# DLRM tower with complex attention: the first tile's softmax on ScalarE, the border between the halves, and the units of the second half put in another order

## The chip, the cores and the metric

The kernel runs on one core of a Trainium2 chip. The metric is the time of one execution on the device in microseconds (us). TensorE is PE, VectorE the DVE, ScalarE ACT, GpSimd POOL, and SyncE SP, which here only issues DMAs.

## The reference, cut to what matters

```python
e = stack([tbl_0[ids[:, 0]], ..., tbl_3[ids[:, 3]]], axis=1)      # strength, (1024, 4, 4)
sr, si = enc_r(x), enc_i(x)          # x (1024, 2048): two-layer encoders -> (1024, N=4, D=512)
ar = qr·kr + qi·ki ; ai = qi·kr - qr·ki        # 8 heads, over the 4 states
w = softmax(sqrt(ar**2 + ai**2 + 1e-8) * HD**-0.5)
attn_r, attn_i = (w @ vr) @ Wo_r.T, (w @ vi) @ Wo_i.T
R = attn_r @ int_Wr - attn_i @ int_Wi ; I = attn_r @ int_Wi + attn_i @ int_Wr     # per state n
phase = arctan2(Ii*Rj - Ri*Ij, Ri*Rj + Ii*Ij)  # states i, j
f = cos(phase) * strength[..., None]
sup_r, sup_i = einsum('bijd,bjd->bd', f, R), einsum('bijd,bjd->bd', f, I)
out = gelu(layernorm(|(sup / norm) measured by meas_M| @ post_W.T))
h = relu(concat([out of all strength rows, x]) @ W_top1 + b_top1); h = relu(h @ W_top2 + b_top2)
y = h @ W_top3                                  # (1024, 1)
```

Both encoders, the attention and the mixing belong to `_L0_rec_ref`; the interference (`phase`, `f`, `sup`) and all behind it close the kernel.

## The kernel before

Every engine has a program of its own, an order written out by hand, with semaphores between the programs; nothing is scheduled by a planner. All matrix products are done in float32 by three matmuls: each operand is split into a high part (ACT writes it, `w_hi`, `a_hi`) and a low part, the rest (the DVE writes it for activations, `a_lo`; the low parts of weights come back from memory as `w_lo`).

The rows of the mini-batch are worked in two halves. The steps of the encoders come first, then a dense block of 24 items (`JOINT`, the first layer of the top network on x), then for each half four **streams**, one for each state n, then the tail. A stream on PE is six products of 48 matmuls: `attn` real and imaginary through `Wo` (cn0, cn1), the mixing of the two with `int_Wr` and `int_Wi` (cn2 and cn3, each used twice). The input of a stream is `at_in`, two chunks (c0, c1) read from the attention output in memory (`att`) and turned on PE (`turn_att`, 16 transposes for each). The turn of c0 of the next stream stands in the middle of the last product of a stream, and waits until the DVE's `real_out` has emptied the bank; c1 is turned in the middle of cn0. In the first stream of half 1, (1,0), both chunks are turned ahead of cn0. Behind each chunk ACT makes the high part (`turned_high`) and the DVE the low part (`turned_low`); behind cn0 and cn1 likewise `turned_product(c)` and `product_low(1, n, c)`. PE wants `product_low(1, n, 0)` for the third product and `product_low(1, n, 1)` for the fourth, the second use of cn2.

R and I leave the banks through `rstage` (ACT copies, then the DVE's `real_out`) and are stored to `ri` (`store_ri` on SP).

While half 0 streams, the DVE scores and softmaxes the heads of half 1 and makes, with POOL, their attention outputs: `own_out` and `late_out` on SP store them to `att`. `at_load(1, 0)` on ACT reads `at_in` for half 1, behind waits for all of those stores. In the dense block ACT's `dense_highs` makes the high parts of the items and is interrupted for the softmax of the first tile (`score_roots(BT)`, `score_exps(BT)`).

While half 1 streams, the interference of half 0 is done in eight **units** k (two for each state or tile index n, f being half of the columns). A unit is: `unit_load` (SP, `rl` from `ri`), `unit_squares` (ACT), `square_sum` (POOL), `unit_roots` (ACT), `zeros` and `unit_vectors` (DVE), `mask_pairs` (POOL), `cosines` and `weights` (DVE), and `finish` (POOL: weigh R and I by `ww`, then add up to `sup`). Two units are done in each stream; unit 2n's `product_low`s lie between these steps on the DVE, in program order. At the very end PE turns `sup` (`turn_sup`), which waits for the last `finish`.

## Time and profile before

| | |
|---|---|
| runs of before | 3094.55, 3096.82, 3103.08 us; median 3096.82 |
| profiled execution | 3094.3 us, its span 3092.5 us |
| busy, share of the span | PE 2906.9 us (94%), DVE 1455.9 (47%), ACT 949.7 (31%), POOL 1439.0 (47%) |
| half 0 streams | 2138 to 2441.8 us |
| half 1 streams | 2472.5 to 2773.7 us |
| tail | from the turn of `sup` at 2788.0 to the end |

The span is the profiled part of one execution; the rest of its time lies around it. Start times are counted from the start of the span. A row of the timeline gives start, duration, engine, line of the kernel, operation, what is written and read, and how many; in square brackets stands how long the engine had been idle ahead of it and what released it.

### The profile page before, as it was taken

To read this page: it belongs to the slowest core of one execution; us is meant where nothing else is said; L and a number is where in the kernel's file an instruction comes from. 1 tells how busy PE (TensorE), PEld (TensorE's weight loads), DVE (VectorE), ACT (ScalarE), POOL (GpSimd) and SP (SyncE) were. 2 spreads that over 40 slices of the span, in tenths; PEclk is the share of its full clock that TensorE was granted. 3 is DMA by queue.
4 is the path that set the end of the run, shared out by engine and by line. 5 is a ranking of instruction groups with operands and counts; after the bars stand their busy time and mean duration, and the time that the engine had idled before them with its cause. 6 is when DMAs were issued, how large, how long until landed. Compare 5 with 4: busy or idle time off the path is not lost.

```text
span 3092.5 us, 35921 instructions
## 1 busy us (share of the span) xinstructions
PE 2906.9 (94%) x12768; PEld 2365.0 (76%) x12768; DVE 1455.9 (47%) x1658; ACT 949.7 (31%) x1526; POOL 1439.0 (47%) x1328
## 2 busy tenths in 40 slices
PE   8999999999999899999999999998899699988998
PEld 7888888888888687888877788877777577775576
DVE  0131021113012167541227655877999578886615
ACT  3244301325320223431022433014233234434224
POOL 7545513655534305727110764716889325453300
PEclk9999999999999999999999999999999899998999
DMA  8777745877754777775587778677788645543231
GB/s 268 242 225 238 235 168 204 283 233 235 243 189 159 249 234 231 213 232 178 171 265 222 241 225 258 223 226 240 236 258 252 201 143 188 189 154 103 82 98 39
DMA packets 438385, 639.49 MB, mean 207 GB/s; under 512 B 41921, under 2 KB 167873, under 8 KB 437698
## 3 DMA queue, kind: packets, MB, share of 16 engines
q1 hardware_dynamic: 322784, 421.63, 43.8%
q10 hardware_dynamic: 109442, 199.21, 19.5%
q0 software_dynamic: 5984, 16.32, 1.8%
q8 instruction: 109, 1.79, 0.2%
q14 instruction: 66, 0.54, 0.1%
HBM read 455.05 MB, written 181.96 MB: 206 GB/s over the span
## 4 chain that ended last, share of the span: by engine, by line
PE 67%; DVE 14%; DMA 7%; issue 5%; POOL 4%; ACT 1%; SPq 1%; ACTq 0%; POOLq 0%; DVEq 0%
PE ps L1461 21%; PE ps L1463 21%; PE ps L1462 20%; DMA raw<-enc_w 3%; DVE prod L1871 2%; PE ps L1486 2%; DVE dots L1875 2%; POOL a_lo L763 1%; PE ps L1657 1%; DVE cc L2139 1%; POOL w_lo L763 1%; DMA raw<-xs 1%; POOL strength L869 1%; DMA w_lo<-enc_lo_scratch 1%; PE ps L1668 1%
## 5 line engine op out<-in xcount | busy, mean ns | idle before, releaser
L999 ACT ACTIVATE w_hi<-raw 128x512 fp32r<-128x512 f32 x756 | 474.0, 631 | 1473.6 <-PE ps L1463 1230.4
L1461 PE MATMUL ps<-w_hi,a_hi 128*128 128x512 f32 x1568 | 619.0, 395 | 41.2 <-ACT w_hi L999 17.3
L1461 PE MATMUL ps<-a_hi,w_hi 128*128 128x512 f32 x1520 | 606.9, 399 | 42.0 <-DVE a_lo L1988 12.0
L1462 PE MATMUL ps<-w_lo,a_hi 128*128 128x512 f32 x1568 | 614.1, 392 | 0.0
L1463 PE MATMUL ps<-w_hi,a_lo 128*128 128x512 f32 x1568 | 613.9, 392 | 0.0
L763 POOL TENSOR_TENSOR w_lo<-raw,w_hi 128x512 fp32r<-128x512 f32 x304 | 394.6, 1301 | 449.2 <-ACT w_hi L999 448.2
L1463 PE MATMUL ps<-a_hi,w_lo 128*128 128x512 f32 x1520 | 599.6, 394 | 0.0
L1462 PE MATMUL ps<-a_lo,w_hi 128*128 128x512 f32 x1520 | 598.6, 394 | 0.0
L1461 PEld LDWEIGHTS ps<-w_hi,a_hi 128*128 128x128 f32 x1568 | 297.3, 190 | 112.6 <-issue 22.4
L1461 PEld LDWEIGHTS ps<-a_hi,w_hi 128*128 128x128 f32 x1520 | 289.6, 191 | 106.0 <-issue 30.8
L839 POOL TENSOR_TENSOR pv<-sm,vv 128x512 f32<-128x512 f32 x128 | 153.0, 1195 | 424.7 <-DVE sm L1911 342.3
L1463 PEld LDWEIGHTS ps<-w_hi,a_lo 128*128 128x128 f32 x1568 | 296.5, 189 | 62.7
L1462 PEld LDWEIGHTS ps<-w_lo,a_hi 128*128 128x128 f32 x1568 | 297.4, 190 | 60.8
L1463 PEld LDWEIGHTS ps<-a_hi,w_lo 128*128 128x128 f32 x1520 | 289.4, 190 | 62.3
L1462 PEld LDWEIGHTS ps<-a_lo,w_hi 128*128 128x128 f32 x1520 | 290.2, 191 | 58.5
L1461 PE MATMUL ps<-w_hi,s_hi 128*128 128x512 f32 x768 | 299.1, 389 | 0.0
L1463 PE MATMUL ps<-w_hi,s_lo 128*128 128x512 f32 x768 | 299.0, 389 | 0.0
L1462 PE MATMUL ps<-w_lo,s_hi 128*128 128x512 f32 x768 | 299.0, 389 | 0.0
L2017 DVE TENSOR_TENSOR stage<-ps,rows 128x512 f32<-128x512 f32 x192 | 119.3, 684 | 316.0 <-PE ps L1463 295.5
L1945 DVE TENSOR_TENSOR hid<-ps,rows 128x512 f32<-128x512 f32 x64 | 39.7, 683 | 454.0 <-PE ps L1463 454.0
L843 POOL TENSOR_TENSOR pv<-pv 128x256 f32<-128x256 f32 x216 | 203.7, 943 | 17.0
L1781 DVE SCALAR_TENSOR_TENSOR s_lo<-ps,cols,s_hi 128x512 fp32r<-128x512 f32 x64 | 43.6, 744 | 343.9 <-ACT s_hi L1010 343.9
(183 smaller groups left out, 3392.9 us busy)
## 6 DMA issues: line engine op xcount, KB each, us to landing
raw<-enc_w SPq DMA_DIRECT2D x560, 256.0 KB, 3.5
enc_lo_scratch<-w_lo SPq DMA_DIRECT2D x288, 256.0 KB, 3.5
w_lo<-enc_lo_scratch ACTq DMA_DIRECT2D x288, 256.0 KB, 3.2
qkv_scratch<-stage ACTq DMA_DIRECT2D x192, 256.0 KB, 2.5
w_lo<-late_lo_scratch ACTq DMA_DIRECT2D x160, 256.0 KB, 2.9
qk<-qkv_scratch SPq DMA_DIRECT2D x156, 256.0 KB, 5.7
raw<-xs SPq DMA_DIRECT2D x80, 256.0 KB, 3.6
late_lo_scratch<-pre_lo SPq DMA_DIRECT2D x64, 256.0 KB
```

The lines of the kernel that those rows point to most:

```text
L763: pool.tensor_tensor(lo, raw[:, j, 0:width], hi.bitcast(F32), ALU.subtract)\
L839: pool.tensor_tensor(pv[:, :].rearrange("p (a d) -> p a d", d=HD), weights[:, :, None].broadcast_to([P, 8, HD]), v[:, c].rearrange("p m (h ...
L843: pool.tensor_tensor(pv2[:, :], pv[:, 0:2 * P], pv[:, 2 * P:4 * P], ALU.add).then_inc(pv_step, 1)
L999: act.activation(dst, raw[:, j, 0:width], ACT.Identity).then_inc(hi_done, 1)
L1461: pe.matmul(out, lh, rh, start=start, stop=False)
L1462: pe.matmul(out, lh, rl, start=False, stop=False)
L1463: return pe.matmul(out, ll, rh, start=False, stop=stop)
L1486: last = pe.transpose(bank(s, b)[:, i * P:(i + 1) * P], src, ident[:, :])
L1781: ins = dve.scalar_tensor_tensor(out=lo, in0=bank(s, b), scalar=bias, in1=hi.bitcast(F32), op0=ALU.add, op1=ALU.subtract)
L1871: dve.tensor_tensor(at.rearrange("p (x m d) -> p x m d", x=2, m=N), Q[:, 0:2, n:n + 1, :].broadcast_to([P, 2, N, P]), K[:, 0:2], ALU.mult)\
L1875: dve.tensor_reduce(dots[:, g, n, 1:3, :].rearrange("p x m -> p (x m)"), at.rearrange("p (a d) -> p a d", d=HD), AX_X, ALU.add)\
L2017: dve.tensor_tensor(stage[:, b, :], bank(s, b), rows[:, D * w:D * (w + 1)], ALU.add).then_inc(bank_free[s], 1)
```

## The change

Three groups of moves, no operation more or less.

1. In the dense block, `score_roots(BT)` stands behind 14 items instead of 18, and `score_exps(BT)` behind 15 instead of 20.
2. At the border of the halves, SP sends out `late_out(10)` right behind `own_out(3)`, then `own_out(4)`; the store of the last mixed states, `store_ri(0, 3)`, moves behind them and behind the next weights. On ACT `at_load(1, 0)` with its waits moves into the end of stream (0,3), ahead of the copies of the imaginary part and of the last weight.
3. In half 1, ACT does the first unit inside stream (1,0) and the units 2n of the later streams at the end of the stream before; the units 2n+1 move ahead by about a product. On SP, `unit_load(2n+1)` goes between the weights of cn1. On POOL, `finish` is cut into `weigh` and `finish`, with the masks of the next unit between. On the DVE, zeros and vectors of unit 2n stand ahead of `turned_low(1, n, 1)`, its cosines and weights ahead of `product_low(1, n, 1)`, and the weights of unit 2n+1 ahead of `real_out`.

The diff, cut to its core:

```diff
@@ SP
                 own_out(3)
-                store_ri(0, 3)
+                late_out(10)
                 own_out(4)
-                late_out(10)
...
             mix_quads(1, 0, (1,))
+            store_ri(0, 3)
...
-                    mix_quads(1, n, (1,))
+                    mix_quads(1, n, (1,), 0, 2)
+                    unit_load(0, n, 1, 2 * n + 1)
+                    mix_quads(1, n, (1,), 2)
                     store_ri(1, n - 1)
                 mix_quads(1, n, (2, 3))
-                if n:
-                    unit_load(0, n, 1, 2 * n + 1)
@@ POOL
+            def weigh(k, f):
+                pool.wait_ge(cos_done, k + 3)
+                for c in range(2):
+                    pool.tensor_tensor(rl[:, f, c], rl[:, f, c], ww[:, :, :], ALU.mult).then_inc(sup_step, 1)
...
+            square_sum(1, 1)
             for n in range(N):
-                square_sum(n * 2 + 1, 1)
+                weigh(n * 2, 0)
                 mask_pairs(n * 2 + 1, 1)
                 finish(n * 2, n, 0)
                 if n < N - 1:
                     square_sum(n * 2 + 2, 0)
+                weigh(n * 2 + 1, 1)
                 finish(n * 2 + 1, n, 1)
                 if n < N - 1:
                     mask_pairs(n * 2 + 2, 0)
+                    square_sum(n * 2 + 3, 1)
@@ ACT, stream
-                if half and n:
-                    unit_squares(n * 2, 0)
                 highs(1, 0, 2)
                 if n:
                     turned_high(half, n, 1)
+                highs(1, 2)
+                if half and n == 0:
+                    unit_squares(0, 0)
+                turned_product(0)
+                if half and n == 0:
+                    unit_roots(0, 0)
                 if half and n:
-                    unit_roots(n * 2, 0)
-                highs(1, 2)
-                turned_product(0)
+                    unit_squares(n * 2 + 1, 1)
                 highs(2)
...
                 if half and n:
                     norm_squares(2 * n - 2, 2 * n)
+                if half and not last:
+                    unit_squares(n * 2 + 2, 0)
...
                     turned_high(half, n + 1, 0)
+                if half and not last:
+                    unit_roots(n * 2 + 2, 0)
...
                 next_high(2)
+                if last and not half:
+                    ...
+                    at_load(1, 0)
                 act.wait_ge(chunk_used, un + 20)
@@ ACT, program
-            dense_highs(RING, JOINT - 6)
+            dense_highs(RING, JOINT - 10)
             score_roots(BT)
-            dense_highs(JOINT - 6, JOINT - 4)
+            dense_highs(JOINT - 10, JOINT - 9)
             score_exps(BT)
-            dense_highs(JOINT - 4, JOINT)
+            dense_highs(JOINT - 9, JOINT)
...
-            at_load(1, 0)
...
-            unit_squares(0, 0)
-            unit_roots(0, 0)
             turned_high(1, 0, 0)
@@ DVE
                 if n:
+                    zeros(n * 2, 0)
+                    strengths(n * 2, n)
+                    unit_vectors(n * 2, 0)
                     turned_low(1, n, 1)
-                    zeros(n * 2, 0)
-                product_low(1, n, 0)
-                strengths(n * 2, n)
-                unit_vectors(n * 2, 0)
-                product_low(1, n, 1)
+                    product_low(1, n, 0)
+                else:
+                    product_low(1, 0, 0)
+                    zeros(0, 0)
+                    strengths(0, 0)
+                    unit_vectors(0, 0)
                 cosines(n * 2, 0)
                 weights(n * 2)
+                product_low(1, n, 1)
                 zeros(n * 2 + 1, 1)
                 unit_vectors(n * 2 + 1, 1)
                 cosines(n * 2 + 1, 1)
+                weights(n * 2 + 1)
                 real_out(1, n)
-                weights(n * 2 + 1)
```

How the rows move, at three places. **The border, on SP** (`att_scratch` holds `att`, `ao` are attention outputs, `ri_scratch` the mixed states; + is the changed kernel):

```order
 L354 DMA raw<-wo 128x512 x4
 L584 DMA att_scratch<-ao_1_64 128x4x128 x2
+L605 DMA att_scratch<-ao 128x4x128 x2
+L584 DMA att_scratch<-ao_0_63 128x4x128 x2
+L354 DMA raw<-wo 128x512 x4
 L565 DMA ri_scratch<-rstage 128x4x512
 L567 DMA ri_scratch<-rstage 128x4x512
-L584 DMA att_scratch<-ao_0_63 128x4x128 x2
-L605 DMA att_scratch<-ao 128x4x128 x2
-L354 DMA raw<-wo 128x512 x4
 L592 DMA rl<-ri_scratch 128x4x256 x4
 L354 DMA raw<-int_w 128x512 x8
```

Both halves of the store of the mixed states are now behind the last attention outputs and four weight loads.

**The border, on ACT**, from the second-to-last weight group of half 0 to the copies of the turned chunks (`a_hi<-ps`); before:

```order
L999 ACTIVATE w_hi<-raw 128x512
L1259 ACTIVATE rstage<-ps 128x512 x4
L997 DMA w_lo<-late_lo_scratch 128x512
L999 ACTIVATE w_hi<-raw 128x512
L1306 DMA sT<-strength_scratch 32x16x4 x4
L1169 DMA at_in_54<-att_scratch 128x4x512
L1169 DMA at_in_55<-att_scratch 128x4x512
L1267 ACTIVATE mm<-rl 128x1024 x2
L1272 ACT_TABLE_LOAD
L1272 ACTIVATE mm<-mm,epsc 128x1024
L1274 ACTIVATE yq<-mm 128x1024
L1008 ACTIVATE a_hi<-ps 128x512 x8
```

and in the changed kernel, where the lines are some 6 to 20 further down:

```order
L1005 ACTIVATE w_hi<-raw 128x512
L1175 DMA at_in_54<-att_scratch 128x4x512
L1175 DMA at_in_55<-att_scratch 128x4x512
L1279 ACTIVATE rstage<-ps 128x512 x4
L1003 DMA w_lo<-late_lo_scratch 128x512
L1005 ACTIVATE w_hi<-raw 128x512
L1326 DMA sT<-strength_scratch 32x16x4 x4
L1014 ACTIVATE a_hi<-ps 128x512 x8
```

The two loads of `at_in` now stand ahead of the copies into `rstage`, and the unit (`mm<-rl` and the roots) no longer stands ahead of the copies of the turned chunks.

**Stream (1,0), on the DVE**, around `product_low(1, 0, 1)` (the line with `mcols`); before:

```order
L1781 SCALAR_TENSOR_TENSOR a_lo<-ps,mcols,a_hi 128x512 x4
L2180 COPY sh<-strength 128x16
L2130 SCALAR_TENSOR_TENSOR mm<-uu,mm 128x1024
L2131 TENSOR_TENSOR uu<-rl,mm 128x1024
L2132 TENSOR_TENSOR uu<-rl,mm 128x1024
L1781 SCALAR_TENSOR_TENSOR a_lo<-ps,mcols,a_hi 128x512 x4
L2139 TENSOR_TENSOR cc<-uu 128x768
L2140 TENSOR_TENSOR mm<-uu 128x768
```

and in the changed kernel, where L1794 is that line and L2171 and L2174 are the weights:

```order
L2157 TENSOR_TENSOR cc<-cc,c_89 128x512
L2157 TENSOR_TENSOR cc<-cc,mm 128x256
L2160 SCALAR_TENSOR_TENSOR cc<-cc,rows 128x1536
L2171 TENSOR_SCALAR ww<-cc,sh 128x256 x4
L2174 SCALAR_TENSOR_TENSOR ww<-cc,sh,ww 128x256 x8
L1794 SCALAR_TENSOR_TENSOR a_lo<-ps,mcols,a_hi 128x512 x4
L2185 TENSOR_TENSOR uu<-mm,yq 128x1024
L2186 TENSOR_SCALAR mm<-mm 128x1024
```

`product_low(1, 0, 1)` stood ahead of the cosines (`cc`) and now stands behind the weights (`ww`), ahead of the zeros of the second unit.

## Rows read from the trace of the kernel before

**Rows 1.** Waits of PE: engine, line, waited for, us in total, times, longest.
```profile
PE ps L1486 <- DVE rstage L2077: 39.5, 6, 9.3
```

**Rows 2.** Timeline of PE, half 1 and its border: start us, duration us, [idle before].
```profile
2463.32 3.46 PE L1486 MATMUL ps<-ident,at_in 128*128 128x128 f32 x16 [21.49 <-DMA at_in<-att_scratch]
...
2472.50 0.50 PE L1461 MATMUL ps<-a_hi,w_hi 128*128 128x512 f32 x1 [3.07 <-DVE a_lo L1779]
...
2541.11 3.65 PE L1486 MATMUL ps<-ident,at_in 128*128 128x128 f32 x16 [6.85 <-DVE rstage L2077]
...
2555.64 1.58 PE L1486 MATMUL ps<-ident,at_in 128*128 128x128 f32 x13
...
2696.72 3.65 PE L1486 MATMUL ps<-ident,at_in 128*128 128x128 f32 x16 [6.77 <-DVE rstage L2077]
...
2787.99 6.67 PE L1486 MATMUL ps<-ident,sup 128*128 128x128 f32 x32 [14.28 <-POOL sup L920]
```

**Rows 3.** Timelines of ACT and DVE, first stream of half 0.
```profile
2150.71 2.40 ACT L1010 ACTIVATE a_hi<-ps,mcols 128x512 fp32r<-128x512 f32 x4
...
2153.74 2.72 DVE L1781 SCALAR_TENSOR_TENSOR a_lo<-ps,mcols,a_hi 128x512 fp32r<-128x512 f32 x4
```

**Rows 4.** Timelines of DVE, SP and ACT at the border of the halves.
```profile
2431.01 2.02 DVE L2049 TENSOR_REDUCE ao<-prod 128x256 f32<-128x1024 f32 x1
...
2444.35 1.67 SPq L584 DMA_DIRECT2D att_scratch<-ao  x2
...
2439.51 0.63 ACT L999 ACTIVATE w_hi<-raw 128x512 fp32r<-128x512 f32 x1 [2.09 <-PE ps L1463]
...
2452.89 1.09 ACTq L1169 DMA_DIRECT2D at_in<-att_scratch  x2
2461.49 2.00 ACT L1267 ACTIVATE mm<-rl 128x1024 f32<-128x1024 f32 x2 [17.06 <-DMA rl<-ri_scratch]
...
2468.10 4.00 ACT L1008 ACTIVATE a_hi<-ps 128x512 fp32r<-128x512 f32 x8
```

**Rows 5.** Tile `at_in`, stretch 2430 to 2475: issue to landing.
```profile
DMA to landing us min/median/max: 10.4/12.2/14.0
```

**Rows 6.** Tile `at_in`, stretch 2673 to 2676, inside half 1: issue to landing.
```profile
DMA to landing us min/median/max: 5.6/7.0/8.3
```

**Rows 7.** Timeline of the DVE, stream 1 of half 1.
```profile
2564.76 2.71 DVE L1781 SCALAR_TENSOR_TENSOR a_lo<-ps,mcols,a_hi 128x512 fp32r<-128x512 f32 x4
...
2575.64 2.73 DVE L1781 SCALAR_TENSOR_TENSOR a_lo<-ps,mcols,a_hi 128x512 fp32r<-128x512 f32 x4 [1.30 <-ACT a_hi L1010]
...
2585.73 3.34 DVE L2158 TENSOR_SCALAR ww<-cc,sh 128x256 f32<-128x256 f32 x4
...
2592.40 1.22 DVE L2172 TENSOR_TENSOR uu<-mm,yq 128x1024 f32<-128x1024 f32 x1
...
2615.97 2.48 DVE L2077 TENSOR_TENSOR rstage<-rstage,ps 128x512 f32<-128x512 f32 x4
```

**Rows 8.** Timeline of the DVE, stream 0 of half 1.
```profile
2486.95 2.73 DVE L1781 SCALAR_TENSOR_TENSOR a_lo<-ps,mcols,a_hi 128x512 fp32r<-128x512 f32 x4 [12.11 <-ACT a_hi L1010]
...
2497.90 2.73 DVE L1781 SCALAR_TENSOR_TENSOR a_lo<-ps,mcols,a_hi 128x512 fp32r<-128x512 f32 x4 [4.49 <-ACT a_hi L1010]
...
2510.20 1.38 DVE L2158 TENSOR_SCALAR ww<-cc,sh 128x256 f32<-128x256 f32 x4
...
2514.91 1.22 DVE L2172 TENSOR_TENSOR uu<-mm,yq 128x1024 f32<-128x1024 f32 x1
...
2516.77 1.22 DVE L2130 SCALAR_TENSOR_TENSOR mm<-uu,mm 128x1024 f32<-128x1024 f32 x1
```

**Rows 9.** Timeline of POOL, second unit of stream 1, and the last weighing.
```profile
2594.31 6.79 POOL L904 TENSOR_TENSOR rows<-mm 128x768 f32<-128x768 f32 x3 [6.36 <-DVE mm L2173]
...
2610.61 1.78 POOL L920 TENSOR_TENSOR sup<-rl 128x256 f32<-128x256 f32 x2
...
2779.51 4.63 POOL L912 TENSOR_TENSOR rl<-rl,ww 128x1024 f32<-128x1024 f32 x2 [10.85 <-DVE ww L2161]
```

More of the change, by code:

```diff
@@ L1224, in stream @@
                     turned_high(half, n, 1)
+                highs(1, 2)
[4 more added lines that the diff above has]
+                    unit_roots(0, 0)
                 if half and n:
-                    unit_roots(n * 2, 0)
-                highs(1, 2)
-                turned_product(0)
+                    unit_squares(n * 2 + 1, 1)
                 highs(2)
+                if half and n == 0:
+                    unit_squares(1, 1)
                 turned_product(1)
-                if half:
-                    unit_squares(n * 2 + 1, 1)
+                if half and n:
+                    unit_roots(n * 2 + 1, 1)
                 act.wait_ge(block_done, n * 2 + (half * (2 * N) + 9 * STEPS + 1))
@@ L1237, in stream @@
                     act.activation(rstage[:, 0, b, :], bank(1, b), ACT.Copy).then_inc(bank_free[1], 1)
-                if half:
-                    unit_roots(n * 2 + 1, 1)
+                if half and n == 0:
+                    unit_roots(1, 1)
                 highs(3)
@@ L1253, in stream @@
                 next_high(2)
+                if last and not half:
+                    act.wait_ge(ao_stored, (POOL_VALUES + 1) // 2 * 32 + 32)
+                    act.wait_ge(ao_b_stored, POOL_VALUES // 2 * 32)
+                    for i in range(2):
+                        act.wait_ge(own_stored[i], 32 * ((len(OWN) + 1 - i) // 2) + 32)
+                    at_load(1, 0)
                 act.wait_ge(chunk_used, un + 20)
@@ L1308, in _ @@
                     .then_inc(strength_loaded, 16)
-            act.wait_ge(ao_stored, (POOL_VALUES + 1) // 2 * 32 + 32)
-            act.wait_ge(ao_b_stored, POOL_VALUES // 2 * 32)
-            for i in range(2):
-                act.wait_ge(own_stored[i], 32 * ((len(OWN) + 1 - i) // 2) + 32)
-            at_load(1, 0)
             def norm_squares(first, last):
@@ L2180, in strengths @@
                 link(dve.tensor_copy(sh[:, :], strength[:, b, :, :].rearrange("p i j -> p (i j)")))
-            zeros(0, 0)
             turned_low(1, 0, 0)
```

3 lines of the change are left out of this document (removed).

## Prediction, made before the changed kernel ran

> **What bounds the kernel now.** I read three views in this order. The page and its table say that TensorE (PE) is busy for 94% of the span, so what can be gained is the time in which it waits, or runs slowly behind a wait. The waits view of PE then names the largest of its waits, 39.5 us in six pieces for the DVE's `real_out` (it writes `rstage`) [rows 1]. The timeline of PE places these and two single ones: 21.49 us for the attention output `at_in` at the border between the two halves, 6.85 and 6.77 us ahead of the turns of half 1 (6.60 at the one between, which is not shown), and 14.28 us ahead of the last turn, that of `sup` [rows 2]. From turn to turn, streams 1 and 2 of half 1 take 155.61 us together, 77.8 each; stream 3 takes 91.27 to the turn of `sup` [rows 2].
>
> In streams 1 and 2 the DVE sets the pace. With A the start of the turn at 2541.11, `product_low(0)` starts at A+23.65, `product_low(1)` at A+34.5, where PE delivers its product; the cosines of the first unit end at A+44.6, its weights at A+51.3, the second unit runs to A+74.8, and `real_out` (2.48) to A+77.3, when PE may turn [rows 7]. So the 77.8 us are one DVE chain behind PE's second product.
>
> **Part 1, the softmax of the first tile.** Its square root and exponential go 4 and 5 dense items ahead. The DVE, which waits for both, comes to the scores of the next tile earlier by about those items. Little of that stays: the DVE then meets `product_low(0)` of stream (0,0) early, and that waits for ScalarE's (ACT's) high part, which follows PE and starts at 2150.71. One bank of it takes 0.6, so the step starts at about 2151.4 in place of 2153.74 [rows 3]: **-2.35 us** for the DVE-bound half 0, which shifts as a whole. Bounds: 0, if a later transfer sets half 0, and -2.4. For the dense items I add nothing: the next `w_hi` is needed only after items that PE is still working on, and a table load and a root on a small tile lie within that lead; without it they cost a part of the 6.6 us that squares, table load and both roots of a whole unit take (2461.49 to 2468.10) [rows 4].
>
> **Part 2, the border.** Before, SP stood at the store of the mixed states (it waits for ACT's copies behind PE's last product), and the last two attention outputs went out behind it, at 2444.35 and 2446.06. ACT issued `at_in` at 2452.89 when they had landed; it landed 10.4 and 14.0 us later [rows 4, 5]. Then ACT did the first unit, which waited 17.06 us for `rl`, and only at 2468.10 the copies of the turned chunks [rows 4]. Now the last value goes out as soon as it is made, the DVE's last output from 2433.0 on (2431.01 + 2.02; with the 8.5 from issue to landing that 2444.35 to 2452.89 shows at most, that is there by 2441.5 and likelier, less crowded, by 2440), and ACT issues `at_in` behind the weight of 2439.51, at 2440.2 [rows 4]. I take a landing of 5.7 for the first chunk and 8.5 for the second, near the 5.6 and 8.3 of a stream's own loads [rows 6]: 2445.9 and about 2449.0. Two turns of 16, which take 3.46 to 3.65 each behind an idle [rows 2], follow without the unit in between, and the first matmul stands at 2452.7 in place of 2472.50: **-19.8 us**. Bounds: -15.1 with the 10.4 of before, -20.5 with a quicker turn. What is moved back, `store_ri(0,3)`, delays `rl` little: its imag half waits for ACT's copies as before.
>
> After an idle of 21.5 us the first product of stream (1,0) took 14.45 us to the DVE's `product_low(0)` (2472.50 to 2486.95), where a product in the midst of a stream takes 10.88 (2564.76 to 2575.64) [rows 2, 7, 8]; with about 0.9 of handover that would be 11.75. PE idles 4 to 5 us now, so I take most of the difference: **-2.1 us** (0 to -2.7).
>
> **Part 3, stream (1,0).** The first unit no longer lies in the border but inside this stream, and `product_low(1)` stands behind its weights. D0 is the time at which `product_low(0)` could start. ACT's squares (2.00) go ahead of it: D0+2.0 to 4.7. The roots follow ACT's high part (2.4) with a table load and two passes, about 3.5, to D0+7.1 (squares to end of roots took 6.6 at the border [rows 4]). Then on the DVE: zeros 1.9 (2514.91 to 2516.77), to 9.0; three unit-vector steps, 1.22 each alone and 6.5 in all beside POOL's mask sums, which take 6.79, to 15.5 [rows 8, 9]; cosines 9.6 (they took that in this stream, 2500.6 to 2510.20 [rows 8], and 7.4 in stream 1, 2578.4 to 2585.73 [rows 7]), to 25.2; weights 4.8 (2510.20 to 2514.91), to 30.0; `product_low(1)` 2.7, to 32.7. PE wants it after two more products, at D0-0.85+21.8 = D0+20.95. That makes a **new stall of 11.8 us**, and about 1.6 of slow matmuls behind it (an estimate: 2.7 were lost behind the longer idle at the border). The old stall of 6.85 at the end of this stream [rows 2] shrinks to about 1. From D0 to the next turn PE took 54.2 us; 54.2 - 6.85 + 11.8 + 1.6 + 1.0 = 61.7: **+7.5 us**. Bounds: +2.6, if vectors and cosines run undisturbed (3.7 and 7.4, a stall of 6.9), and +9.3, if the DVE sets the end of this stream too.
>
> **Part 4, streams 1 and 2.** The zeros and vectors of the first unit now lie ahead of the chunk-1 turn, and the cosines follow `product_low(0)` without waiting for PE's second product: A+26.4 to 35.7 (9.3, as in stream (1,0)); weights to 40.5; `product_low(1)` to 43.2, where PE needs it at A+44. The second unit took 23.5 (2592.4 to 2615.97) [rows 7]; for 18.1 of it POOL's masks, weighting and sums ran beside it (2594.31 to 2612.39) [rows 9]. Alone it would be 13.0 (1.9 + 3.7 + 7.4 as above). Now POOL weighs as soon as the first weights are there, 2.7 us of it beside `product_low(1)`, and its masks fall on the vectors: zeros 3.7, vectors 6.1, cosines 10.5 = 20.3, to A+63.5; weights to 68.3; `real_out` to 70.8. PE alone needs 77.8 - 6.8 = 71.0, and 69 if it turns without a wait (16 in about 1.9 for 3.65, by the 13 in 1.58 [rows 2]). So the DVE and PE nearly meet, at 71.0 per stream: **2 x (71.0 - 77.8) = -13.6 us**. Bounds: -7.2 with a second unit of 23.5 (74.2 per stream), -17.6 with 69.
>
> The new order feeds a loop: POOL's finish frees `rl` for the next load, ACT squares and roots it, and the DVE's zeros wait for that ahead of the turned chunk. The load goes out between two weight loads on SP, ahead of two of the four `wo` quarters and the stores; what is queued behind it there are weights with a lead, so I price that at nothing, and at 1 us per us if `rl` is later than its lead of some 8 us.
>
> **Part 5, the last stream.** The last weights stood behind `real_out`, and POOL began at 2779.51 and took 8.5 us to the turn of `sup` at 2787.99 [rows 2, 9]. Now the weights end at A+68.3 and POOL at A+76.8, while PE's products end at A+77.0 (2787.99 - 14.28) [rows 2]; the turn then waits only for the copies out of the banks, about 2.3, near the 2.48 of `real_out`: A+79.3 for A+91.27: **-12.0 us** (-11.1 to -12.6). The tail behind shifts with it; its first loads still follow the store of the mixed states behind PE's last product, so I leave 3 us either way.
>
> **Sum.** -2.35 - 19.8 - 2.1 + 7.5 - 13.6 - 12.0 = -42.4 us. The profiled execution took 3094.3; that gives 3051.9. The median of the runs shown is 2.5 above it: 3054.4, and I say **3055**.
>
> **The rivals.** *The DVE stays the bound.* The second unit keeps its 23.5, stream (1,0) costs +9.3, and the gain is 42.4 - 6.4 - 1.8 = 34, less 1 to 2 for the tail: **3064**. For it: in [rows 7, 9] DVE work of 13.0 and POOL work of 18.1, which alone is shorter (weighting and sums take 8.5 there and 11.3 here), took 23.5 together, near to one after the other. Against it: 2.7 us of POOL's work moves to a step that reads PSUM.
>
> The Trainium skill, "SBUF — State Buffer", Who interferes with whom, says that a DVE instruction with two SBUF inputs contends with a GpSimd instruction that reads SBUF, and that the one who is second blocks fully. By that rule no work of the two runs at once, the second unit stays near its 23.5 wherever POOL's work begins, and this rival's time comes out. The trace agrees in part: [rows 7, 9] show both engines stretched, the DVE from 13.0 to 23.5, but not one stopped while the other ran.
>
> *PE is the bound throughout.* The stall in stream (1,0) is 6.9 and a stream takes 69: the gain is 42.4 + 4.9 + 4.0 = 51, **3046**. For it: the uncontended lengths exist in the trace; against it: POOL's work only moves, it doesn't shrink.
>
> *`at_in` is no quicker.* It now meets the stores of the attention outputs, and lands in 10.4 as before: 4.7 lost, **3059**.
>
> *Slower than before.* The loop of part 4 closes late: `rl` must be stored free by POOL, loaded, squared, rooted, and only then may the DVE's in-order queue reach the low part of the turned chunk, for which PE waits. Each us beyond the lead costs three streams one us each. To end 9.3 us above before it would have to eat 42 + 9: 17 us per stream beyond the lead, a load about 25 us late, so **3104** at that point and more behind it. The longest wait for `rl` in the trace is the 17.06 at the crowded border [rows 4]. Half of that lateness would end within 0.3% of before.
>
> **How the numbers follow.** A measurement of this kernel can tell about 0.3% (9.3 us) from no change. Forecast 0.52 (3049 to 3060), the DVE as the bound 0.20, PE as the bound 0.13, `at_in` no quicker 0.06, the late loop 0.09, of which 0.05 end within 0.3% and 0.04 slower. So faster 0.91, same 0.05, slower 0.04. The range takes in the first four with the tail's 3 us: 3041 to 3075.
>
> **What the changed profile would show.** Part 1: the wait of the DVE for the first root is gone, and `product_low(0)` starts 2 us earlier. Part 2: `at_in` is issued some 13 us earlier and PE's 21.5 us gap is 4 to 5. Part 3: a new wait of PE for the DVE's `a_lo` (`product_low`) of 7 to 13 us about 33 us into stream (1,0). Part 4: the gaps of 6.6 to 6.9 ahead of the turns are 0 to 2, and turns are 71 apart. Part 5: 14.28 is about 2.5. I am wrong if the `rl` load appears as a wait of ACT or the DVE ahead of the turned chunks, if the gap at the border keeps over 10 us, or if the second unit grows beyond 23.5.

## The result, and the profile after

The changed kernel took 3051.15 us (median of four runs, 3047.48 to 3052.26) against 3097.4 of the kernel before (3094.55 to 3103.08): a ratio of 0.9846, 95% interval 0.9829 to 0.9863. Forecast were 3055 and a range of 3041 to 3075. The profiled execution has a span of 3049.6 us where before had 3092.5: 42.9 less, and the sum of the prediction said 42.4. A second profiled execution of the changed kernel (e9 below) has a span of 3053.6, 38.9 less, so that an agreement to 0.5 is partly chance. The terms behind the sum fit less evenly, and two of them needed experiments.

The page's first lines say little: PE's busy time falls by 10 us, its share rises by one point.

```profile
span 3049.6 us, 35920 instructions
...
PE 2896.9 (95%) x12768; PEld 2355.4 (77%) x12768; DVE 1452.7 (48%) x1658; ACT 949.2 (31%) x1526; POOL 1440.4 (47%) x1328
```

The waits view of PE (what it waited for, total us, times, longest) shows what went, against [rows 1], and what is new: `real_out` falls from 39.5 to 21.1, of which half 1 keeps two pieces of 1.1, `at_in` has 5.6 as its longest (at the start of half 0; 4.34 at the border), and a single wait of 12.9 for a `product_low` (L1794) is new.

```profile
PE ps L1499 <- DVE rstage L2090: 21.1, 5, 8.0
...
PE ps L1474 <- DVE a_lo L1794: 12.9, 1, 12.9
...
PE ps L1499 <- DMA at_in<-att_scratch: 10.6, 3, 5.6
```

The timeline of PE from the border on (start, duration, in brackets the idle time ahead and what ended it) answers [rows 2] line by line:

```profile
2444.01 3.60 PE L1499 MATMUL ps<-ident,at_in 128*128 128x128 f32 x16 [4.34 <-DMA at_in<-att_scratch]
...
2452.83 0.50 PE L1474 MATMUL ps<-a_hi,w_hi 128*128 128x512 f32 x1 [2.54 <-DVE a_lo L1792]
...
2500.31 0.80 PE L1474 MATMUL ps<-w_hi,a_hi 128*128 128x512 f32 x1 [12.85 <-DVE a_lo L1794]
...
2530.13 1.91 PE L1499 MATMUL ps<-ident,at_in 128*128 128x128 f32 x16
...
2602.11 1.94 PE L1499 MATMUL ps<-ident,at_in 128*128 128x128 f32 x16 [1.16 <-DVE rstage L2090]
...
2672.29 1.94 PE L1499 MATMUL ps<-ident,at_in 128*128 128x128 f32 x16 [1.12 <-DVE rstage L2090]
...
2749.03 3.69 PE L1499 MATMUL ps<-ident,sup 128*128 128x128 f32 x32 [2.25 <-ACT rstage L1279]
```

From these starts, the path of PE in stretches. H is the end of PE's last product of half 0 (2441.83 before, 2439.67 after), S the first product of half 1, T1 to T3 the turns ahead of its streams 1 to 3, and `sup` the last turn.

| stretch | before | after | difference | forecast | after, second profile (e9) |
|---|---|---|---|---|---|
| start of the span to H | 2441.83 | 2439.67 | -2.2 | -2.35 | 2442.08 |
| H to S, the border | 30.67 | 13.16 | -17.5 | -19.8 | 12.32 |
| S to T1, stream (1,0) | 68.61 | 77.30 | +8.7 | -2.1 + 7.5 | 75.10 |
| T1 to T3 | 155.61 | 142.16 | -13.45 | -13.6 | 142.57 |
| T3 to `sup` | 91.27 | 76.74 | -14.5 | -12.0 | 76.73 |
| `sup` to the end | 304.5 | 300.6 | -3.9 | 0, within 3 | 304.8 |

### The profile page after: what moved, and what is told of

The parts are those of the page before. It is cut to its first block and busy times, and to the rows that moved or that the text cites. A ratio compares the mean times of both kernels' runs of the same rounds, so it can differ in the third digit from the quotient of the medians.

```text
span 3049.6 us, 35920 instructions
## 1 busy us (share of the span) xinstructions
PE 2896.9 (95%) x12768; PEld 2355.4 (77%) x12768; DVE 1452.7 (48%) x1658; ACT 949.2 (31%) x1526; POOL 1440.4 (47%) x1328
## 5 line engine op out<-in xcount | busy, mean ns | idle before, releaser
L1474 PE MATMUL ps<-w_hi,a_hi 128*128 128x512 f32 x1568 | 620.9, 396 | 52.7 <-DMA w_lo<-enc_lo_scratch 15.4
L1474 PE MATMUL ps<-a_hi,w_hi 128*128 128x512 f32 x1520 | 605.7, 398 | 44.0 <-DVE a_lo L2001 11.8
L1794 DVE SCALAR_TENSOR_TENSOR s_lo<-ps,cols,s_hi 128x512 fp32r<-128x512 f32 x64 | 43.6, 745 | 342.1 <-ACT s_hi L1016 342.1
L843 POOL TENSOR_TENSOR pv<-pv 128x256 f32<-128x256 f32 x216 | 195.6, 906 | 16.9
```

The source lines that it names most:

```text
L843: pool.tensor_tensor(pv2[:, :], pv[:, 0:2 * P], pv[:, 2 * P:4 * P], ALU.add).then_inc(pv_step, 1)
L1474: pe.matmul(out, lh, rh, start=start, stop=False)
L1794: ins = dve.scalar_tensor_tensor(out=lo, in0=bank(s, b), scalar=bias, in1=hi.bitcast(F32), op0=ALU.add, op1=ALU.subtract)
```

## The experiments

All times below are read against H, S, T1 to T3 of the same execution, because what lies ahead of H differs by up to 11 us between executions of nearly the same program there (H lies at 2438.7 to 2450.4 in the kernels of this study). A difference of a few us in a total says nothing; in a stretch it does.

### Which part brings what

Three kernels make one part each. The first (e1) is the kernel before with the new places of the softmax:

```diff
-            dense_highs(RING, JOINT - 6)
+            dense_highs(RING, JOINT - 10)
             score_roots(BT)
-            dense_highs(JOINT - 6, JOINT - 4)
+            dense_highs(JOINT - 10, JOINT - 9)
             score_exps(BT)
-            dense_highs(JOINT - 4, JOINT)
+            dense_highs(JOINT - 9, JOINT)
```

> The kernel before with part 1 alone (the softmax of the first tile behind 14 and 15 dense items). Theory: the DVE's first product_low of stream (0,0) starts directly behind ACT's high part, near 2151 in place of 2153.74; all of half 0 then ends 2 to 3 us earlier, and the border of the halves keeps its 30.7 us from PE's last product of half 0 to the first of half 1, since the stores and at_in shift with it: a gain of about 2.2 us, below what one run can tell, so read from the trace. Rival one, the DVE's 13 us wait is worth its length: half 0 ends 10 to 13 us earlier. Rival two, a transfer sets half 0: nothing moves behind 2160.

One execution took 3088.4. H came at 2438.68, 3.2 earlier, 2.4 of it from the start of the first stream on (300.84 for 303.24), and the border stayed as it was (31.7). The timeline of the DVE shows where its wait of 13 us for the root went; before, and with part 1:

```profile
2121.12 0.29 DVE L1917 TENSOR_REDUCE mx<-sm 128x32 f32<-128x128 f32 x1 [13.27 <-ACT sm L1021]
```

```profile
2108.38 0.28 DVE L1917 TENSOR_REDUCE mx<-sm 128x32 f32<-128x128 f32 x1 [1.18 <-ACT sm L1021]
...
2130.77 1.50 DVE L1863 TENSOR_TENSOR qk<-qk 128x512 f32<-128x512 f32 x1 [3.68 <-DMA qk<-qkv_scratch]
...
2150.68 2.73 DVE L1781 SCALAR_TENSOR_TENSOR a_lo<-ps,mcols,a_hi 128x512 fp32r<-128x512 f32 x4 [5.95 <-ACT a_hi L1010]
```

The DVE has the early time, and waits it away, 3.68 for the next scores' load and 5.95 for ACT's high part, which follows PE. Only some 3 us at `product_low` (2153.74 before [rows 3]) are gained: from the first matmul of stream (0,0) to the turn of the next stream 71.25 us passed before and 67.96 pass now.

The second (e2) is the kernel before with the new order on SP, and `at_load(1, 0)` with its waits behind `next_high(2)` in stream (0,3):

```diff
                 own_out(3)
-                store_ri(0, 3)
-                own_out(4)
                 late_out(10)
+                own_out(4)
...
             mix_quads(1, 0, (1,))
+            store_ri(0, 3)
...
                 next_high(2)
+                if last and not half:
...
+                    at_load(1, 0)
...
-            at_load(1, 0)
```

> The kernel before with part 2 alone (the order of the stores on SP, and the load of at_in inside the end of stream (0,3)); the first unit stays ahead of the copies of the turned chunks on ACT. Theory: at_in is issued near 2440 and landed by 2450, and PE turns it then, but ACT still waits for rl of the first unit, now stored a few us later, and makes the high parts of the chunks only near 2468 to 2472; the first product of half 1 stands at 2470 to 2476 where it stood at 2472.50: gain 0, within 3 us either way, ratio 0.999 to 1.001. Rival, the border's gain belongs to the earlier load by itself: the first product near 2453 and a time 15 to 20 us lower, ratio 0.994 to 0.995.

The ratio is 1.0005 (0.9991 to 1.002). The transposes came 18 us earlier (19 in the changed kernel), and PE then stood as long for the next thing:

```profile
2445.15 3.42 PE L1487 MATMUL ps<-ident,at_in 128*128 128x128 f32 x16 [4.76 <-DMA at_in<-att_scratch]
2448.79 1.99 PE L1487 MATMUL ps<-ident,at_in 128*128 128x128 f32 x16 [0.21 <-DMA at_in<-att_scratch]
2473.07 0.80 PE L1462 MATMUL ps<-a_hi,w_hi 128*128 128x512 f32 x1 [22.29 <-DVE a_lo L1780]
```

The timeline of ACT names it: the first unit stood ahead of the copies of the chunks (L1008) and waited for `rl`.

```profile
2462.07 2.00 ACT L1273 ACTIVATE mm<-rl 128x1024 f32<-128x1024 f32 x2 [19.07 <-DMA rl<-ri_scratch]
...
2468.66 4.00 ACT L1008 ACTIVATE a_hi<-ps 128x512 fp32r<-128x512 f32 x8
```

The third (e3) is the changed kernel with both of these put back, in short:

```diff
-            dense_highs(RING, JOINT - 10)
+            dense_highs(RING, JOINT - 6)
...
                 own_out(3)
-                late_out(10)
+                store_ri(0, 3)
                 own_out(4)
+                late_out(10)
...
-            store_ri(0, 3)
...
-                    at_load(1, 0)
...
+            at_load(1, 0)
```

> The changed kernel with parts 1 and 2 as before, so part 3 of the change alone (the units of half 1). Theory: at_in is issued near 2453 as before and turned from 2463 on; ACT has no unit ahead of its copies, so the first product comes at about 2470, 2.5 earlier; stream (1,0) costs 9 more, streams 1 and 2 give 13.5, the last 14.5, the tail 4: a gain of about 26 us, time near 3071, ratio 0.990 to 0.993. With the run of part 2 alone this says whether the border's gain is only there when both are made (sum of the parts 2 + 0 + 26 = 28, together 46). Rival, the units alone carry the border too: gain over 40.

Ratio 0.9915 (0.9891 to 0.9939), 3069.6 us: 25 to 26 less than before, as expected. Its border is 27.0 (2444.38 to 2471.34).

```profile
2465.43 3.68 PE L1498 MATMUL ps<-ident,at_in 128*128 128x128 f32 x16 [21.05 <-DMA at_in<-att_scratch]
```

So the border is 30.7 before, 32.7 with part 2 alone, 27.0 with part 3 alone, and 13.2 with both: two waits of nearly the same length stood side by side, one for `at_in`, one for `rl`, and taking away either leaves the other. The parts by themselves bring 2 to 3, 0 and 26; together they bring 46.

### Is the new stall what stream (1,0) costs?

In e5 the changed kernel makes the low part for PE's fourth product ahead of the cosines:

```diff
                     unit_vectors(0, 0)
+                    product_low(1, 0, 1)
                 cosines(n * 2, 0)
                 weights(n * 2)
-                product_low(1, n, 1)
+                if n:
+                    product_low(1, n, 1)
```

> The changed kernel with one move on the DVE in stream (1,0): the low part for PE's fourth product goes ahead of the cosines of the first unit instead of behind its weights. Theory, the stall of 12.85 us in stream (1,0) is not what this stream costs: the DVE's work up to real_out is the same sum in another order. The stall is gone or under 1 us, the work up to real_out ends where it did, and PE waits 12 to 15 us for real_out ahead of the next turn instead; from the first product of half 1 to the turn of sup the time stays within 3 us of the changed kernel's 296.2 (2452.83 to 2749.03), ratio to before 0.983 to 0.987. Rival, the stall is the cost: that stretch is 10 to 13 us shorter, ratio near 0.981.

The ratio is 0.9872 (0.9845 to 0.9899). The stall is gone, and PE waits for the same DVE some 25 us later:

```profile
2461.57 0.50 PE L1474 MATMUL ps<-a_hi,w_hi 128*128 128x512 f32 x1 [1.65 <-DVE a_lo L1792]
...
2538.10 3.65 PE L1499 MATMUL ps<-ident,at_in 128*128 128x128 f32 x16 [16.40 <-DVE rstage L2090]
```

From S (2461.57) to T1 76.5 pass, to `sup` 296.4; the changed kernel has 77.3 and 296.2 (75.1 and 294.4 in its second profile). A stall of 12.85 us turned into one of 16.4: the DVE's work in this stream is the bound, and where PE waits for it is a matter of order. From the zeros of the first unit to the end of `real_out` the DVE has no pause, and in the changed kernel it ends that work 75.9 us behind S:

```profile
2474.48 1.23 DVE L2185 TENSOR_TENSOR uu<-mm,yq 128x1024 f32<-128x1024 f32 x1 [2.56 <-ACT yq L1294]
...
2526.26 2.48 DVE L2090 TENSOR_TENSOR rstage<-rstage,ps 128x512 f32<-128x512 f32 x4
```

These 54.3 us are 54.2 in the second profile and in e4, e10 and e12, and 56.4 in e5.

In e6 the kernel of e4 (below) does the first unit earlier in stream (1,0), on ACT (first piece) and on the DVE:

```diff
-                highs(1, 2)
                 if half and n == 0:
                     unit_squares(0, 0)
+                    highs(1, 2, 3)
+                    unit_roots(0, 0)
+                    highs(1, 3)
+                else:
+                    highs(1, 2)
                 turned_product(0)
-                if half and n == 0:
-                    unit_roots(0, 0)
...
+                    zeros(0, 0)
                     product_low(1, 0, 0)
-                    zeros(0, 0)
...
                 cosines(n * 2, 0)
+                if n == 0:
+                    product_low(1, 0, 1)
                 weights(n * 2)
-                product_low(1, n, 1)
+                if n:
+                    product_low(1, n, 1)
```

> The run with the sT loads later, and the first unit ahead in stream (1,0): ACT's squares stand behind two weights of the second product, its roots behind the third, ahead of the high part of the first product, and the DVE's zeros ahead of product_low(0); the low part for the fourth product stands behind the cosines, ahead of the weights. Theory, this stream is bound by the DVE from the first zeros on, so it ends as much earlier as the zeros start: zeros 10 us behind the first product's half, near 15.5 us behind the first matmul of half 1 instead of 20.0 (2477.94 less 2457.96), the stall 3 to 6 us in place of 12.5, the next turn 3 to 6 us earlier against the first matmul. Rival, rl is not there so early: ACT waits for it, the high part of the first product is late, and PE stalls in the third product.

One execution, 3057.2. The rival held: ACT waited for `rl`, and the zeros came at S+18.8 (2468.13 less 2449.38), not 15.5.

```profile
2461.34 1.06 ACT L1289 ACTIVATE mm<-rl 128x1024 f32<-128x1024 f32 x1 [5.13 <-DMA rl<-ri_scratch]
```

The stall shrank to 5.98, but the turn then waited 7.17 for `real_out`, and S to T1 is 78.0 (76.0 in e4). The zeros came 1.2 earlier than in e4 all the same, but from them to the end of `real_out` the DVE now took 59.1 us: in this order more of its steps were stretched (the weights ahead of `real_out` took 5.47 for 3.38).

### Does the order at the end of a stream matter?

The kernel of e6, with `real_out` first in streams 0 to 2 (e7):

```diff
+                if n < N - 1:
+                    real_out(1, n)
                 weights(n * 2 + 1)
-                real_out(1, n)
+                if n == N - 1:
+                    real_out(1, n)
```

> The run before it in this list with one move more: real_out ahead of the weights of the second unit again in streams 0 to 2 (4.8 us of DVE work leave the way to the turn), but not in the last stream. Theory, the DVE's real_out is what the turns wait for in streams 0 to 2: the waits of 1.1 us ahead of the turns of streams 2 and 3 vanish, stream (1,0) ends up to 4.8 earlier, and turns follow each other at 69 to 70 us; 5 to 7 us less in all from the first matmul of half 1 to the turn of sup. Rival, the later weights delay POOL's finish and with it the load and roots of the next units: new waits of ACT for rl or of PE for the low part of the turned chunk, and nothing is gained.

One execution, 3065.8. Stream (1,0) got shorter (S to T1 71.2, where the kernel of e6 has 78.0), but the following streams longer: T1 to T2 75.1, T2 to T3 73.3, T3 to `sup` 80.8, where the changed kernel has 72.0, 70.2 and 76.7. The waits ahead of the turns of streams 2 and 3 are gone, as expected, and three others stand in their place (PE, stream 1):

```profile
2541.13 0.50 PE L1476 MATMUL ps<-a_hi,w_hi 128*128 128x512 f32 x1 [1.62 <-DVE a_lo L1794]
...
2564.24 0.47 PE L1476 MATMUL ps<-a_hi,w_hi 128*128 128x512 f32 x1 [1.33 <-DMA w_lo<-late_lo_scratch]
...
2579.86 0.50 PE L1476 MATMUL ps<-w_hi,a_hi 128*128 128x512 f32 x1 [1.57 <-DVE a_lo L1796]
```

The middle one leads through two queues. POOL's `finish` follows the later weights, SP's load of `rl` follows POOL (2550.79), and the `wo` weights queued behind that load on SP reach ACT late:

```profile
2558.32 0.63 ACT L1005 ACTIVATE w_hi<-raw 128x512 fp32r<-128x512 f32 x1 [8.47 <-DMA raw<-wo]
```

In the changed kernel that same wait of ACT is 5.81 and no PE wait follows: the lead of these weights is used up to within some 1.3 us (an estimate: 8.47 less the 1.33 that PE waited, less 5.81).

The kernel of e7, with `store_ri(0, 3)` cut into its two stores (e8):

```diff
                 own_out(4)
+                store_real(0, 3)
...
             mix_quads(1, 0, (1,))
-            store_ri(0, 3)
+            store_ri(0, 3, False)
```

> The run before it in this list with one move more: the real half of the last mixed states of half 0 is stored ahead of the four weight loads at the border, the imaginary half behind them as in the changed kernel. In the changed kernel both stores are issued near 2443 and rl only at 2454.5, when they have landed. Theory, the two stores and the loads of at_in share the same transfers, so that less is left behind the imaginary store: rl is issued 2 to 4 us earlier. at_in may land up to 2 us later. As a sum of the moves of this list, the time is 10 to 16 us under the changed kernel, ratio to before 0.980 to 0.982. Rival, at_in meets the earlier store and lands 3 us or more later, and the border loses what the unit gains: no lower than the run before.

Ratio 0.9873 (0.9843 to 0.9903), 3057.9 us. Against H, `rl` was issued only 1.1 earlier (13.7 behind H for 14.8), while `at_in` took 9.3 and 12.9 to land (6.8 and 10.5 in e7), and the border grew to 15.4 from 10.5. S to T1 fell by 3.3 (67.9), so the border lost more than the stream won, as the rival said. Its profiled execution is 8.3 below that of e7, but H lies 6.6 earlier in it.

```profile
2450.98 3.68 PE L1507 MATMUL ps<-ident,at_in 128*128 128x128 f32 x16 [7.17 <-DMA at_in<-att_scratch]
```

The changed kernel with the old order in the last stream only (e12):

```diff
-                weights(n * 2 + 1)
-                real_out(1, n)
+                if n == N - 1:
+                    real_out(1, n)
+                weights(n * 2 + 1)
+                if n < N - 1:
+                    real_out(1, n)
```

> The changed kernel with one move: in the last stream of half 1 the last weights stand behind real_out again, as before the change. Theory of the prediction, the order of these two steps is what made the last wait: the wait ahead of the turn of sup comes back to 10 us or more. Rival, most of that wait came from the DVE's chain being late against PE's end (real_out at 2772 to 2775 for products that ended at 2773.7), and the chain is 10 us earlier now: the weights then end 2.5 later than in the changed kernel, and the wait ahead of the turn of sup is 3.5 to 5 us instead of 2.25.

The wait ahead of `sup` became 5.07, and T3 to `sup` 79.5 for 76.7:

```profile
2753.57 5.69 PE L1499 MATMUL ps<-ident,sup 128*128 128x128 f32 x32 [5.07 <-POOL sup L923]
```

So, beside the other moves, the swap of the last two steps is worth 2.8 of the 14.5 us that the last stream gained (one execution, read in a stretch). Some 9 come from the DVE's chain being earlier against PE. Before, it ended the last weights at 2779.43, 5.7 behind PE's last product (2773.7); in e12 it ended them 3.6 ahead of it, with the old order. The rest, 2.5, is PE's own time (part 5 below). Before:

```profile
2772.24 2.48 DVE L2077 TENSOR_TENSOR rstage<-rstage,ps 128x512 f32<-128x512 f32 x4
...
2776.05 3.38 DVE L2161 SCALAR_TENSOR_TENSOR ww<-cc,sh,ww 128x256 f32<-128x256 f32 x8
```

### What held the border

In e4 (and e10, the same kernel timed) the changed kernel issues the loads of `sT` behind the copies:

```diff
-            act.wait_ge(strength_stored, 16)
-            for i in range(N):
-                act.dma_start(sT[i * BLOCK:(i + 1) * BLOCK, :, :].rearrange("b (t q) j -> b t q j", q=N),
...
             turned_high(1, 0, 0)
             turned_high(1, 0, 1)
+            act.wait_ge(strength_stored, 16)
+            for i in range(N):
+                act.dma_start(sT[i * BLOCK:(i + 1) * BLOCK, :, :].rearrange("b (t q) j -> b t q j", q=N),
...
```

> The changed kernel with one move: the four small loads of sT on ACT's queue stand behind the copies of the turned chunks instead of ahead of them. In the changed kernel the issue of the fourth takes 7.54 us behind the loads of at_in, and ACT's copies start at 2449.66 though PE's first transposes end before 2447. Theory, that issue is why the first product comes at 2452.83 and not at the 2450.4 that the sum gave with the shift of part 1: copies from 2445 on, PE's wait for a_lo (2.54) under 0.6, the first product near 2450.5: 2.3 us less. Rival, the landing of the second chunk sets the first product: copies earlier, product within 0.5 of 2452.8.

In the changed kernel the timeline of ACT and its queue reads so. The idle time of L1014 is put down to PE, but PE's first transposes had started at 2444.01, and the copies begin at once when the queue's last issue is over:

```profile
2437.54 0.94 ACTq L1175 DMA_DIRECT2D at_in<-att_scratch  x2
...
2442.07 7.54 ACTq L1326 DMA_DIRECT2D sT<-strength_scratch  x1
2449.66 4.03 ACT L1014 ACTIVATE a_hi<-ps 128x512 fp32r<-128x512 f32 x8 [7.38 <-PE ps L1499]
```

With the loads behind, the copies start 1.2 us after the first transpose, and the wait of 2.54 ahead of S is gone:

```profile
2453.22 0.60 ACT L1014 ACTIVATE a_hi<-ps 128x512 fp32r<-128x512 f32 x1 [4.00 <-PE ps L1499]
```

The border is 11.3. Whether that shows in the time was then asked with both kernels on one chip, beside a further try at stream (1,0) (e9 is the changed kernel unaltered):

> The changed kernel once more, as the measure for the runs beside it on the same chip. Ratio to before 0.983 to 0.987 as it was; from PE's last product of half 0 to the first of half 1 13 us, from there to the turn of stream 1 of half 1 77, to the turn of sup 219, the tail 300 to 301.

> The kernel with the sT loads behind the copies of the turned chunks, timed. In one look at it the stretch from PE's last product of half 0 to the end of the span was 604.0 us where the changed kernel has 609.9 (border 1.8 less, stream (1,0) 1.3 less, the other streams 1.5, the tail 1.4), though its time was 3052 since what lies ahead of the second half's border ran 7 longer there. Theory, the move saves 2 to 6 us: the issue of the fourth load no longer holds ACT for 7 us. A median 2 to 6 below the changed kernel's on the same chip. Rival, the difference is that of two executions: within 1.5 us of it.

The changed kernel: 3052.31 (ratio 0.9853, 0.9827 to 0.9879); with the loads behind: 3052.32 (0.9853, 0.9828 to 0.9879). The totals show no difference, but the four runs of each spread over 7 to 8 us. The stretches say more: the borders are 12.3 and 11.0, S to `sup` 294.4 and 292.8. From H to `sup` the changed kernel took 309.3 and 306.7 in its two profiles, with the loads behind it is 304.8 (e4) and 303.8 (e10). The move frees ACT, as expected, and the two profiles of each kernel point to a gain of 2 to 6 us, which the totals can't confirm. The tail's part of e4's gain was that of an execution: the changed kernel's own tail is 300.6 in one profile and 304.8 in the other.

The further try (e11) is the kernel of e4 with two moves in stream (1,0):

```diff
                 cosines(n * 2, 0)
+                if n == 0:
+                    product_low(1, 0, 1)
                 weights(n * 2)
-                product_low(1, n, 1)
+                if n:
+                    product_low(1, n, 1)
...
+                if n == 0:
+                    real_out(1, 0)
                 weights(n * 2 + 1)
-                real_out(1, n)
+                if n:
+                    real_out(1, n)
```

> The kernel with the sT loads later, and two moves on the DVE in stream (1,0) alone: the low part for the fourth product ahead of the first weights (behind the cosines), and real_out ahead of the second weights. Theory, the stall is 4.8 shorter (12.5 to about 7.7), and real_out 4.8 earlier, so that the turn of stream 1 comes 4 to 5 us earlier against the first product of half 1; of that up to 3.6 is given back in stream 1, where the low part of the turned chunk stands behind those weights (the run with real_out first in streams 0 to 2 showed streams of 73 to 75). In sum 0 to 4 below the run beside it. Rival, POOL's finish and the load behind it on SP come later by 2.5 and the weights queued behind that load reach ACT late: nothing gained or a loss of up to 3.

Ratio 0.9874 (0.9846 to 0.9902). S to T1 is 72.8 (76.0 in the kernel of e4), T1 to T2 76.5 (70.4 there): the 3 us gained are lost twice over one stream later, again with ACT standing 8.38 for `raw<-wo`. No version of this study has a time below the changed kernel's.

## Why the prediction was right, point by point

**Part 1** held by its own step: `product_low(0)` of stream (0,0) follows ACT's high part, and the run with part 1 alone showed that the wait of 13 us goes into two others. Its place in the span, 2153.74 before and 2150.82 after, does not show this, since the second profile of the changed kernel has 2153.21, and H at 2442.08 as before. What shows it is the distance from the first matmul of stream (0,0) to the next turn: 71.1 to 71.3 in the three kernels with the old places of the softmax (before, e2, e3), 68.0 to 68.5 in all with the new ones but e7 (72.1). That H came out at -2.2 for -2.35 is luck of the one execution.

**Part 2** was mis-sized by 2.3: -17.5 for -19.8. Two prices were too low. `at_in`, issued at 2437.54, landed 6.4 and 10.3 later, not 5.7 and 8.5; the 8.3 of [rows 6] was taken from a quieter stretch (DMA share 0.77 from 2673 to 2684, against 0.99 from 2437.5 to 2448.3 in the changed kernel). And a step was missing: when `at_load` moves ahead on ACT, the four small loads of `sT` come to stand behind it on ACT's queue; the issue of the fourth took 7.54, against 0.51 where they stood ahead (the kernel of e3). With the `sT` loads behind the copies, in e4 and e10, the border was 1 to 2 us shorter. The prediction had named what `store_ri` is moved past, but not what `at_load` is moved past on its own queue. That both `at_in` and the unit had to go, which it put into one term, is what e2 and e3 show.

**The first product** was to give 2.1; in the profiled execution it gave nothing (13.8 from S to ACT's squares behind it, 13.7 to ACT's next step before), in the second profile of the same kernel 1.7 (12.1). The granted clock inside the product tells the two apart: 0.88 from 2452.83 to 2466.6, as it was before (0.88 from 2472.5 to 2486.2), and 1.00 in the second profile, where PE had waited 0.93 ahead of S and not 2.54. So a border that is 17 us shorter did not by itself make the product quicker. The stated bounds (0 to 2.7) held, the value was a guess within them.

**Part 3** held in its steps: the zeros began 8.0 us behind the end of the first product, the weights ended at 31.1 and `product_low(1)` at 33.8, for 8.0, 30.9 and 33.6 forecast, and the stall was 12.85 for 11.8. The stream took 1.2 more than forecast. The way in which it was told needs a correction: the sum adds up the stall as the cost, and e5 shows that the cost is the DVE's work between the zeros and `real_out`, the case that the prediction had as its upper bound (+9.3).

**Part 4** held: 142.2 for two streams, 142.0 forecast. With A the turn at 2530.13, `product_low(0)` starts at A+23.5, `product_low(1)` at A+40.6, the second unit ends at A+64.6 (21.4 long, 20.3 forecast), and `real_out` ends at A+71.8:

```profile
2553.66 2.73 DVE L1794 SCALAR_TENSOR_TENSOR a_lo<-ps,mcols,a_hi 128x512 fp32r<-128x512 f32 x4 [2.45 <-ACT a_hi L1016]
...
2570.68 2.72 DVE L1794 SCALAR_TENSOR_TENSOR a_lo<-ps,mcols,a_hi 128x512 fp32r<-128x512 f32 x4
...
2594.78 1.38 DVE L2171 TENSOR_SCALAR ww<-cc,sh 128x256 f32<-128x256 f32 x4
...
2599.49 2.48 DVE L2090 TENSOR_TENSOR rstage<-rstage,ps 128x512 f32<-128x512 f32 x4
```

The rival in which the second unit keeps its 23.5 did not come, though its ground is partly there. The rule of the Trainium skill ("SBUF — State Buffer", Who interferes with whom), that a DVE instruction with two SBUF inputs and a GpSimd one that reads SBUF exclude each other, would leave the two engines' work one behind the other. The trace agrees in the main: 13.0 of DVE work became 21.4 beside POOL. The same section exempts a DVE instruction with at most one SBUF input, outside the modes that use two ports, and that is where the forecast and this rival parted: POOL's weighing runs beside `product_low(1)`, which reads a bank of PSUM and took 2.72, as it does alone. The first step of the zeros behind it took 3.37 where it takes 1.22 alone, and ended 1.1 us behind POOL's weighing (2575.61), as if it had been stopped until then:

```profile
2570.84 4.77 POOL L911 TENSOR_TENSOR rl<-rl,ww 128x1024 f32<-128x1024 f32 x2 [10.46 <-DVE ww L2174]
...
2573.32 3.37 DVE L2185 TENSOR_TENSOR uu<-mm,yq 128x1024 f32<-128x1024 f32 x1
```

So the prediction's reading, that neither engine is stopped while the other runs, is doubtful for this step.

The load of `rl` between two weight loads on SP, priced at nothing, was free here, but only just: ACT waits 5.81 for the weights behind it and PE does not, and in e7 and e11, with POOL 2.5 later, PE does. One of the prediction's signs of being wrong did appear: ACT waited 14.32 us for `rl` ahead of the turned chunk of stream 1. The roots, the zeros and the low part of c1 follow it in the program, and PE waited 1.09 us for that low part:

```profile
2529.33 1.06 ACT L1287 ACTIVATE mm<-rl 128x1024 f32<-128x1024 f32 x1 [14.32 <-DMA rl<-ri_scratch]
```

```profile
2551.27 0.50 PE L1474 MATMUL ps<-a_hi,w_hi 128*128 128x512 f32 x1 [1.09 <-DVE a_lo L1792]
```

Such a wait of ACT is mostly time in which it has nothing else to do: ahead of streams 2 and 3 it is 9.66 and 9.46, and PE shows no wait of this kind there.

**Part 5** came out at -14.5 for -12.0. It names the swap first, but its sum rests on the earlier chain of part 4 as well, and the swap alone is worth 2.8 (e12). What it lacked is the quicker turn at the stream's start: 16 transposes took 1.94 behind 1.1 us of idle, at a granted clock of 1.00 (2.4 GHz), and 3.65 behind 6.8 [rows 2], at 0.50 (1.2 GHz). The windows of the last stream (us, then PE, PEld, DVE, ACT, POOL busy, granted clock, DMA share, GB/s), before and after:

```profile
2696.70:2773.70 77.00, 76.98 (x344) 64.19 (x344) 64.12 (x74) 30.84 (x50) 38.47 (x20) 0.97 0.39 126
```

```profile
2672.30:2749.00 76.70, 74.48 (x344) 61.83 (x345) 63.69 (x75) 31.00 (x52) 45.85 (x25) 1.00 0.44 144
```

2.5 us of PE's own time are gone with a granted clock of 1.00 for 0.97; 1.7 of them are the turn's. In streams 1 and 2 the same effect was in the sum only as a bound.

**The tail's** -3.9 is not the change's: a second profile of the changed kernel has 304.8, as before had, and the kernel of part 1 alone (e1) has 300.6. So the sum was right by 0.5 with errors of 1 to 4 us that cancelled: the border, the first product and stream (1,0) 5.6 too good, the last stream and the tail 6.4 too bad. That they cancelled so well is luck: with the second profile the same sum is 3.5 too good. The rivals are answered by the parts: the second unit took 21.4 and not 23.5, a stream 71.1 and not 69, the first chunk of `at_in` landed after 6.4 and not 10.4, and the loop cost PE one wait of 1.09.

## What to carry to other kernels

Where an engine waits for two things that end within a few us of each other, an edit that removes one is worth little until the other goes too (here 0 and 3.7 of 17.5 us); look for the second wait in the program order of the engine in between (here ACT's unit ahead of the copies). A stall is not a cost by itself: add up the work of the engine that is waited for over the whole stage, and if that sum is the stage's length, moving the stall only renames it. When an instruction that issues a DMA is moved, list what it now stands ahead of on its own queue as well. And before a few us are credited to an edit, take a second profile of the same kernel: here H, the first product and the tail moved by 2 to 4 us between two.

## What was not expected of the hardware

A small DMA (8 KB) issued behind two large ones on the same engine's queue held that engine: the fourth `sT` issue took 7.54 and 6.79 us in two executions of the changed kernel and 7.67, 6.69 and 6.70 in e2, e5 and e12, all with `at_in` ahead of it, and 0.51 in before, e1 and e3, with `at_in` behind it. In those five it ended 1.2 to 1.4 us behind the landing of the second chunk of `at_in` (2448.28 and 2449.61 in the changed kernel); what it waited for in the queue is not shown. And two executions of one program, alike in streams 2 and 3 to 0.1 us, differed by 4 us in the tail and by 1.7 in the first product behind the border.
